# Pairs of tiles between the stages of a gated block, filler matmuls in TensorE's waits, and weight splits placed later

### What is the reference?

```python
x = x + tanh(g_xattn[0]) * smooth_quant_expert(layernorm(x), fside, ctx)   # stage a: SmoothQuant int8, silu(gate) * up, SmoothQuant down
x = x + tanh(g_ffn[0]) * hadamard_ffn(layernorm(x), w_up, w_down)          # stage b: fwht, row quantisation, ternary weights, relu^2
x = x + tanh(g_xattn[1]) * attention(layernorm(x), ctx, Wq, bq, Wk, bk)    # stage c: q, k from ctx, softmax(q k^T), layernorm(x) @ P
x = x + tanh(g_ffn[1]) * moe(layernorm(x), ...)                            # stages r, s, d: norm and router, shared expert, 32 routed experts, top 4

def smooth_quant_linear(x, w):                 # stage a, twice
    s = sqrt(max|x| by column / max|w| by column)
    xs, ws = x / s, w * s
    x_scale, w_scale = max|xs| by row / 127, max|ws| by row / 127
    return (round(xs / x_scale) @ round(ws / w_scale).T) * x_scale * w_scale.T
```

### What does the change do?

- Stage a adds its result to X by pairs of tiles, and stage b takes statistics, root and shift by pairs.
- Stage c does the same behind stage b; its transposes and products with the attention matrix are also done pair by pair, on TensorE, ScalarE and VectorE. In the last batch the final additions stand behind both pairs.
- In stage a the row maximum of the first operand is taken before the second operand's columns are scaled; a semaphore (q_scaled) guards the bank that the second scaling reads.
- The four tanh of the gates stand behind the first normalisation. A tanh of a constant column stands at ScalarE's start.
- keep_clock(n) puts n matmuls of 512 bfloat16 columns, whose result nobody reads, ahead of waits of TensorE in batch 0: 115 in all.
- The table of turns is new on all engines. In it the last splits of the shared expert's down weights (s) stand among and behind the last pieces of r and d on ScalarE and VectorE.

Of the table the first and the last line for each engine are shown.

```diff
@@ -39 @@
 TURNS = {
     "PE": (
-        "a21 t1 a18 b2 a2 b4 a2 c1 b2 a2 b2 a2 c1 b2 c1 a2 b1 c1 b1 c1 b2 a4 b1 a2 b1 a2 b1 a2 b1 a1 b1 a1 b1 a1 c1 "
...
-        "b2 c1 b4 c2 b4 c2 b6 c2 b6 c1 b1 c1 b4 c1 b1 c1 b3 c8"
+        "a25 t1 a18 b2 c1 a2 c1 a2 c1 b3 a1 c1 b1 a1 c1 b2 c1 b2 a3 b2 a1 b2 a1 b1 a1 b1 a1 c1 b1 a2 b1 a2 c1 a1 b1 "
...
+        "c1 b1 c2 b1 c1 b1 c8"
     ),
     "ACT": (
-        "a4 t6 a1 t1 a13 s1 a1 t1 a2 t2 a2 t2 a9 b6 a4 b4 c1 b4 c1 b2 c1 b2 a4 b2 a2 b1 a2 b1 a4 b1 a2 b1 a2 c1 a1 "
...
-        "b1 c8 s11 r2 d1 r1 d1 r2 d1 r2 d1 r1 d2 r4"
+        "a4 t2 a17 s1 t6 a2 t4 a13 b6 c3 b4 c1 b2 a5 b2 a1 b1 a1 b1 a3 b1 c1 b1 a2 b1 a1 b2 a1 b1 a1 b1 a2 c2 b1 c1 "
...
+        "b1 r1 c1 r2 c1 r5 b1 r2 b2 c2 b1 c11 s1 r2 s1 d1 s1 r1 d1 s1 r2 s1 d1 s1 r2 d1 s1 r1 s1 d2 s3 r4"
     ),
     "DVE": (
-        "a20 s1 t1 a2 t1 a2 t1 a1 t1 a3 t1 a1 t1 a3 t3 a6 b3 a1 b1 a6 b6 a2 b1 a3 b3 a1 b1 a2 c1 a3 b4 a1 b7 c1 b1 "
...
-        "c1 s3 c1 s2 c1 s1 r3 s2 r1 r2 d1 r1 d1 r2 d1 r2 d1 r1 d2"
+        "a20 s1 a4 t1 a2 t1 a1 t1 a1 t1 a1 t1 a3 t4 a10 b1 a2 b1 a2 b3 a2 b1 a3 b2 a3 c1 b3 a1 c1 b1 a1 b1 a1 b3 a1 "
...
+        "r2 s1 d1 s1 r2 d1 s1 r1 d2 s3"
     ),
     "POOL": (
-        "a3 b1 a3 c1 b1 a1 r1 a1 r1 a1 c1 b1 a2 r2 a1 c1 b1 r2 c1 r2"
+        "a4 b2 a2 c1 a1 b2 c1 a1 r2 a1 c1 a1 b2 a1 c1 r2 a1 b2 c2 r2 c2 r2"
     ),
     "SP": (
-        "a2 c2 a2 c1 a1 r1 a1 c1 r1 s16 r1 s12 r2"
+        "a2 c2 a2 c1 a2 r1 c1 s14 r1 s2 r1 s12 r2"
     ),
 }
@@ -163 @@
         q_inv = sem("q_inv")
+        q_scaled = sem("q_scaled")
         q_magic = sem("q_magic")
@@ -526 @@
                 sp.wait_ge(rows_cleared, 16 * BATCH)
-                sp.wait_ge(a_used, BATCH)
+                sp.wait_ge(a_used, 2 * BATCH)
                 for n, (src, c0, cn) in enumerate(SHARED_PIECES):
@@ -640 @@
                 for b in range(BATCH):
-                    pool.wait_ge(b_var, b + 1)
-                    pool.tensor_tensor(rstd["b"], veps["b"], mhalf4, ALU.pow).then_inc(b_root, 1)
-                    yield
+                    for u in range(0, TPB, 2):
+                        pool.wait_ge(b_var, 2 * b + u // 2 + 1)
+                        pool.tensor_tensor(rstd["b"][:, u:u + 2], veps["b"][:, u:u + 2], mhalf4[:, u:u + 2],
+                                           ALU.pow).then_inc(b_root, 1)
+                        yield
 
...
                 for b in range(BATCH):
-                    pool.wait_ge(c_var, b + 1)
-                    pool.tensor_tensor(rstd["c"], veps["c"], mhalf4, ALU.pow).then_inc(c_root, 1)
-                    yield
+                    for u in range(0, TPB, 2):
+                        pool.wait_ge(c_var, 2 * b + u // 2 + 1)
+                        pool.tensor_tensor(rstd["c"][:, u:u + 2], veps["c"][:, u:u + 2], mhalf4[:, u:u + 2],
+                                           ALU.pow).then_inc(c_root, 1)
+                        yield
 
@@ -687 @@
             act.wait_ge(const_in, 16)
-            act.wait_ge(gates_in, 64)
-            act.activation(tg[:, 0:1], gates[:, 0:1], ACT.Tanh)
-            act.activation(tg[:, 2:3], gates[:, 1:2], ACT.Tanh)
-            act.activation(tg[:, 1:2], gates[:, 2:3], ACT.Tanh)
-            act.activation(tg[:, 3:4], gates[:, 3:4], ACT.Tanh).then_inc(tanh_ready, 1)
+            act.activation(tg[:, 0:1], tab[:, 0:1], ACT.Tanh)
+            act.drain()
+
+            def gates_tanh():
+                act.wait_ge(gates_in, 64)
+                act.activation(tg[:, 0:1], gates[:, 0:1], ACT.Tanh)
+                act.activation(tg[:, 2:3], gates[:, 1:2], ACT.Tanh)
+                act.activation(tg[:, 1:2], gates[:, 2:3], ACT.Tanh)
+                act.activation(tg[:, 3:4], gates[:, 3:4], ACT.Tanh).then_inc(tanh_ready, 1)
 
@@ -733 @@
                                        scale=rstd["a"][:, t:t + 1]).then_inc(a_xn, 1)
+                        if b == 0 and t == TPB - 1:
+                            gates_tanh()
                         yield
@@ -832 @@
                 for b in range(BATCH):
-                    act.wait_ge(b_nb, b + 1)
                     for t in range(TPB):
+                        act.wait_ge(b_nb, 2 * b + t // 2 + 1)
                         act.activation(xnB[:, t, :], xtile(TPB * b + t), ACT.Identity, bias=nb["b"][:, t:t + 1],
@@ -892 @@
                         yield
-                    act.wait_ge(c_nb, b + 1)
-                    for t in range(TPB):
-                        if t >= 2:
-                            act.wait_ge(c_xnT, TPB * b + t - 1)
-                        act.activation(xnC[:, t % 2, :], xtile(TPB * b + t), ACT.Identity, bias=nb["c"][:, t:t + 1],
-                                       scale=rstd["c"][:, t:t + 1]).then_inc(c_xn, 1)
-                        yield
-                        if t >= 1:
-                            act.wait_ge(c_xnT, TPB * b + t)
-                            act.activation(xnCT[:, :, (t - 1) * P:t * P], bank[6 + (t - 1) % 2].rearrange("p (j t) -> p j t", j=DC),
+                    for u in range(0, TPB, 2):
+                        act.wait_ge(c_nb, 2 * b + u // 2 + 1)
+                        for t in (u, u + 1):
+                            if t >= 2:
+                                act.wait_ge(c_xnT, TPB * b + t - 1)
+                            act.activation(xnC[:, t % 2, :], xtile(TPB * b + t), ACT.Identity, bias=nb["c"][:, t:t + 1],
+                                           scale=rstd["c"][:, t:t + 1]).then_inc(c_xn, 1)
+                            yield
+                        for t in (u, u + 1):
+                            act.wait_ge(c_xnT, TPB * b + t + 1)
+                            act.activation(xnCT[:, :, t * P:(t + 1) * P], bank[6 + t % 2].rearrange("p (j t) -> p j t", j=DC),
                                            ACT.Copy).then_inc(c_xT, 1)
                             yield
-                    act.wait_ge(c_xnT, TPB * (b + 1))
-                    act.activation(xnCT[:, :, (TPB - 1) * P:], bank[6 + (TPB - 1) % 2].rearrange("p (j t) -> p j t", j=DC),
-                                   ACT.Copy).then_inc(c_xT, 1)
-                    yield
 
@@ -1038 @@
 
+            def keep_clock(n):
+                for i in range(n):
+                    pe.matmul(bank[5], tab[:, 0:P // 2].bitcast(BF16), tab[:, 0:2 * P].bitcast(BF16),
+                              start=(i == 0), stop=(i == n - 1))
+
             def stage_a():
                 for b in range(BATCH):
+                    if b == 0:
+                        keep_clock(20)
                     pe.wait_ge(a_fside_in, 16 * (b + 1))
@@ -1047 @@
                         yield
+                    if b == 0:
+                        keep_clock(5)
                     pe.wait_ge(a_xn, TPB * (b + 1))
@@ -1057 @@
                         yield
+                    if b == 0:
+                        keep_clock(6)
                     pe.wait_ge(q_s, 2 * b + 1)
...
                     yield
+                    if b == 0:
+                        keep_clock(20)
                     for t in range(2 * TPB):
                         pe.wait_ge(q_magic, 16 * b + t + 1)
+                        if t == 1:
+                            pe.wait_ge(q_scaled, b + 1)
                         if t >= 2:
@@ -1086 @@
                         yield
+                    if b == 0:
+                        keep_clock(14)
                     pe.wait_ge(a_act, b + 1)
...
                         yield
+                    if b == 0:
+                        keep_clock(10)
                     pe.wait_ge(q_s, 2 * b + 2)
...
                     yield
+                    if b == 0:
+                        keep_clock(18)
                     for u in range(TPB):
@@ -1127 @@
             def rows_in(b, t):
+                if b == 0 and t == 0:
+                    keep_clock(22)
                 pe.wait_ge(b_xn, TPB * b + t + 1)
@@ -1283 @@
                         yield
-                    for t in range(TPB):
-                        pe.wait_ge(c_xn, TPB * b + t + 1)
-                        if t < 2:
-                            pe.wait_ge(c_pT, TPB * b + t + 3)
-                        else:
-                            pe.wait_ge(c_xT, TPB * b + t - 1)
-                        for j in range(DC):
-                            last = pe.transpose(bank[6 + t % 2][:, j * P:(j + 1) * P], xnC[:, t % 2, j * P:(j + 1) * P], ident)
-                        last.then_inc(c_xnT, 1)
-                        yield
-                    for t in range(TPB):
-                        if t < 2:
-                            pe.wait_ge(c_xT, TPB * b + t + 3)
-                        else:
-                            pe.wait_ge(c_done, TPB * b + t - 1)
-                        for j in range(DC):
-                            last = pe.matmul(bank[6 + t % 2], xnCT[:, j, t * P:(t + 1) * P], probT[:, j, :],
-                                             start=(j == 0), stop=(j == DC - 1))
-                        last.then_inc(c_mix, 1)
```

(121 more changed lines are left out.)

### Where does the old version spend its time?

How to read it: one execution, slowest core, us unless ns; L and a number is a source line. 1 busy time by engine, 2 the same in 40 slices (tenths; PEclk the granted TensorE clock), 3 DMA queues, 4 the chain that set the end, 5 groups by cost and what they waited for, 6 DMA issues and landing times.

```text
span 1246.6 us, 16334 instructions
## 1 busy us (share of the span) xinstructions
PE 1113.1 (89%) x6419; PEld 667.1 (54%) x6436; DVE 801.9 (64%) x1411; ACT 588.3 (47%) x887; POOL 165.1 (13%) x163
## 2 busy tenths in 40 slices
PE   3549889789899787999999999999999999999993
PEld 2325445445454343444444446777778778775441
DVE  4577887988988954532441234676676676773765
ACT  3745765884777753530220223555555555552210
POOL 0000010000000000000057600000000000001776
PEclk8669899899898988999999999999999999999997
DMA  8150140116004207470035572999999999984776
GB/s 327 54 185 18 35 152 18 34 67 254 18 1 139 81 34 193 157 324 1 1 144 207 194 216 72 295 290 309 310 302 302 302 273 283 279 209 163 224 225 206
DMA packets 181388, 215.03 MB, mean 172 GB/s; under 512 B 90816, under 2 KB 126272, under 8 KB 180800
## 3 DMA queue, kind: packets, MB, share of 16 engines
q1 hardware_dynamic: 171072, 180.43, 48.2%
q0 software_dynamic: 10240, 33.56, 8.2%
HBM read 125.62 MB, written 67.37 MB: 155 GB/s over the span
## 4 chain that ended last, share of the span: by engine, by line
PE 68%; DVE 13%; ACT 5%; DMA 5%; DVEq 3%; POOL 3%; issue 2%; SPq 1%; ACTq 0%; POOLq 0%
PE banks L1381 20%; PE banks L1334 13%; PE banks L1393 10%; PE banks L1359 7%; PE banks L1168 4%; PE banks L1302 3%; DMA rows_mem<-expert_rows,small_u 2%; POOL rows_mem L680 2%; PE banks L1143 2%; DVE small L1467 2%; PE banks L1190 2%; PE banks L1038 1%; ACT arena L713 1%; DVE small L1431 1%; DVEq L1466 1%
## 5 line engine op out<-in xcount | busy, mean ns | idle before, releaser
L1381 PE MATMUL banks<-rows_mem,arena 128*128 128x256 f16 (+1 forms) x2304 | 256.8, 273 | 1.0 <-issue 1.0
L1381 PEld LDWEIGHTS banks<-rows_mem,arena 128*128 128x128 f16 (+1 forms) x2304 | 234.4, 106 | 25.7 <-issue 1.2
L1334 PE MATMUL banks<-rowsT_mem,arena 128*128 128x512 f16 x924 | 203.6, 381 | 0.4 <-DVE arena L1771 0.4
L1334 PEld LDWEIGHTS banks<-rowsT_mem,arena 128*128 128x128 f16 x924 | 90.5, 98 | 110.9 <-issue 2.4
L680 POOL DMA_INDIRECT rows_mem<-expert_rows,small_u x64 | 71.8, 1122 | 454.6 <-DMA expert_rows<-arena 435.4
L1393 PE MATMUL banks<-arena 128*128 128x512 f16 (+1 forms) x576 | 129.7, 379 | 0.4 <-DVE arena L1938 0.4
L1359 PE MATMUL banks<-arena 128*128 128x512 f16 x528 | 114.8, 379 | 0.1
L949 ACT ACTIVATE arena<-banks 128x512 f32<-128x512 f32 x44 | 26.2, 595 | 173.8 <-PE banks L1334 173.8
L1006 ACT ACTIVATE arena<-banks 128x256 f32<-128x256 f32 (+1 forms) x96 | 36.7, 382 | 129.4 <-PE banks L1381 127.5
L1393 PEld LDWEIGHTS banks<-arena 128*128 128x128 f16 (+1 forms) x576 | 56.2, 98 | 61.9 <-issue 0.8
L1771 DVE SCALAR_TENSOR_TENSOR arena<-banks,arena 128x512 f32<-128x512 f32 x44 | 30.4, 690 | 90.5 <-ACT arena L949 89.4
(11 more groups left out here) (200 smaller groups left out, 1553.4 us busy)
## 6 DMA issues: line engine op xcount, KB each, us to landing
dispatched_rows<-arena SPq DMA_DIRECT2D x4, 4096.0 KB, 15.8
expert_rows<-arena SPq DMA_DIRECT2D x32, 512.0 KB, 5.6
rows_mem<-in_L_ffn_w_gate_dram SPq DMA_DIRECT2D x16, 704.0 KB, 6.5
rows_mem<-in_L_ffn_w_up_dram SPq DMA_DIRECT2D x16, 704.0 KB, 7.7
arena<-in_L_ffn_w_gate_dram SPq DMA_DIRECT2D x16, 704.0 KB, 5.8
arena<-in_L_ffn_w_up_dram SPq DMA_DIRECT2D x16, 704.0 KB, 7.4
shared_pairs<-arena SPq DMA_DIRECT2D x3, 2816.0 KB, 24.3
rows_mem<-in_L_ffn_w_down_dram SPq DMA_DIRECT2D x16, 512.0 KB, 4.6
```

Of the source, the lines that this page charges most:

```text
L1334: last = pe.matmul(bank[gate_bank(b, c) + w], wt[:, wp, j, c * P:(c + 1) * P], XRT[:, b, xp, j, :], start=(n == 0 and j == 0), stop=(n == ...
L1381: last = pe.matmul(bank[2 + c][0:fn, w * CAP:(w + 1) * CAP], wt[:, wp, j, f0:f0 + fn], erT[s][:, xp, j, :], start=(n == 0 and j == 0), sto ...
```

### How long did it take before?

| | |
|---|---|
| time, median of 3 runs (lowest to highest) | 1247.81 us (1244.06 to 1250.76) |
| the profiled execution | 1248.44 us, span of its trace 1246.6 us |
| TensorE (PE) busy | 1113.1 us, 89% of the span |
| PE busy, 0 to 93 us | 41.5 us |
| PE busy, 93 to 468 us | 326.0 us |
| PE busy, 468 to 500 us | 24.8 us |
| PE busy, 620 to 1200 us | 577.7 us |
| VectorE (DVE), ScalarE (ACT), GpSimd (POOL) busy | 801.9, 588.3, 165.1 us |

### What happened to the run time?

The kernel needs nearly the same time, 0.49% less.

The changed kernel takes 1242.85 us, median of 7 runs (1237.51 to 1245.50), against 1248.73 us before, also of 7 runs; the ratio is 0.9951, 95% interval 0.9928 to 0.9974. It is faster by about 6 us, where 27.6 were forecast; the profiled execution took 1241.76 us.

| point | before, us | after, us | lead, us |
|---|---|---|---|
| stage a's first tiles added to X (before: all four, after: a pair) | 80.4 | 74.8 | 5.6 |
| first Hadamard transposes on TensorE | 87.0 | 94.5 | -7.5 |
| last addition of the Hadamard stage | 469.4 | 466.5 | 2.9 |
| last addition of the attention | 496.3 | 483.2 | 13.1 |
| router's last matmul | 533.9 | 527.0 | 6.9 |

What follows compares the result with a forecast made beforehand. TensorE was taken as nearly full after about 500 us, so an earlier end of the first part counts. Gains 3.4 + 2.2 + 4 + 5 + 6 + 7 = 27.6 us gave 1220 us, range 1203 to 1240.

Steps and rivals of the forecast that it cites:

- the start: Start of stage a: tanh behind the first normalisation saves 3.4 us, first operand's row maximum before the second scaling 2.2 us.
- the hand-over by pairs: First part: adding and normalising by pairs, instead of after all four tiles, hands over about 4 us earlier.
- the clock: TensorE, 30 to 62 us and the next 31: 115 filler matmuls should hold 2.4 GHz, counted as 5 us.
- the middle: From 93 to 468 us TensorE idles about 49 us; handing over by pairs, attention included, may win 6.
- the end: Down splits ahead of the last normalisations, their loads and splits on the chain from 482 to 495 us: gain 7 us.
- The rival in the forecast: If the clock stays low, 115 fillers cost 58 us, more than their waits: 1262 us; chance of slower 0.10.

### Why the forecast of 1220 us was too low

The sum of 27.6 us had six terms: 3.4 and 2.2 for the start, 4 for the hand-over by pairs, 5 for the clock, 6 for the middle, 7 for the end. The direction was right and the size wrong, 5.9 us. The main cause: up to the last addition of the Hadamard stage, pairs and new order cost 3.0 us where 10 were counted as a gain, and the fillers cost 3.5 where 5 were. So of the 20.6 us counted up to that point, 2.9 arrived there (466.5 us against 469.4).

- **Pairs and middle, +10 forecast, -3.0 measured at that point.** With pairs and the new order but no fillers, and the old start, the last Hadamard addition came at 472.4 us, 3.0 later than before. The forecast priced the shorter addition and never read what the table puts behind it. The first pair is in X at 74.8 us (before: four tiles at 80.4), yet ScalarE begins the Hadamard normalisation at 85.8, before at 86.0, since batch 1's statistics, normalisation and columns come first. Without the last 22 fillers the Hadamard stage's first transposes came at 88.1 us and its first product, the rotation, at 99.3 (before: 87.0 and 92.0). With batch 0's Hadamard work put first at that one place, also without the 22, the transposes came at 83.6 but the rotation at 102.4, and the time was 1235.83 us against 1233.75 with the place as it was. TensorE's idle time from 93 to 468 us, which the forecast wanted to fill, is 47.8 us after and 49 before: work was moved between batches.
- **Clock, +5 forecast, a loss of 3.5 us measured at that point.** The granted clock rose from 0.61 to 0.72 from 30 to 62 us, and that bought nothing: with all 115 fillers out the last Hadamard addition came at 463.0 us, with the first 93 of them at 463.5, with all at 466.5. The kernel without any took 1238.74 us, 4.1 less than with all, though the intervals of the two ratios overlap (0.9908 to 0.9952, 0.9928 to 0.9974). In that stretch ScalarE is busy 25.95 of the 32 us, as before (25.99), and TensorE, beside its fillers, still waits 9.3 us for ScalarE and VectorE. The Trainium skill (TensorE: Matmul & The Clock Gate, "What's actually happening") says that the throttled state is the default and activity releases it; the trace agrees, and here the higher clock was worth nothing, as TensorE waited for other engines. The last 22 fillers stood behind operands that were ready and held the chain for 6.67 us. Cut to 8 columns each, at an equal count of instructions, they put the last Hadamard addition at 462.9 us, 3.6 earlier, and the kernel at 1239.74 us, 3.1 less (intervals overlap here too). The rival in the forecast, fillers longer than the waits they stand in, was real for these 22; its other half, a clock that stays low for all 115, was not.
- **Start, +5.6 forecast, +9.4 measured there.** Without fillers the last Hadamard addition came at 463.0 us with the new start and at 472.4 with the old one. With the tanh and the row maximum put back, the kernel without the 22 fillers took 10.4 us more. In the old order the same two edits gave 1.3 us (1246.80 us, ratio 0.9991, interval 0.998 to 1.0003), as ScalarE was held by sums until 32.5 us; the one trace of that run, 4.5 us below its median, has the last Hadamard addition 3.4 us earlier than before. So the term was mis-sized, because the forecast took the start and the order for separable.
- **End, +7 forecast, about +3 measured, by another mechanism.** The forecast said that down loads and splits held up the last normalisations. With the new place of the splits alone the kernel became 2.8 us slower (1251.20 us, ratio 1.0027, interval 1.001 to 1.0045), and the attention ended at 496.0 us, as before. What brought the attention's end forward is the attention by pairs: 16.7 us from the last Hadamard addition to its end, before 26.9, so 10.2 gained; it is 16.7 too with all the splits put back ahead of the norm. Then 6.2 were lost up to the router's last matmul (43.8 us in place of 37.6), as splits and norm now share ScalarE and VectorE with the first shared products, which wait 5.0 us for VectorE (0.4 before), and 1.3 more up to the down products. The splits had to go somewhere: with all of them ahead of the norm the changed kernel took 1252.20 us. That the term's sign was right is luck in part: the wait that it named was not the one that ended the attention.

Added up to the last Hadamard addition: 9.4 - 3.0 - 3.5 for the fillers (466.5 less 463.0) = 2.9. Behind it: 10.2 - 6.2 - 1.3 = 2.7. Together 5.6, the lead at the down products, which the rest keeps. The parts are not additive in general: the start's 9.4 and 1.3 show it. Not settled is which piece of the new order costs the 3.0 us; pairs were not run in the old order.

### What carries over to other kernels?

In a kernel with a fixed order, price an earlier hand-over at the next engine's start, not at the producer's end: read in the new order what stands between. Before fillers for the clock are put in, check that the wait is longer than they are and that TensorE sets the pace behind it: here the last 22 ran on when their operands were ready, and the others gained nothing. Before a piece is moved off a chain, move it alone: here the splits filled waits of the old order, and their new place alone cost 2.8 us.

### What did the runs show of the hardware that was not expected?

TensorE stops among the router's short matmuls, for nothing that the profile shows: 2.06 us before (24 of 192 matmuls left), 2.81 after (12 left), 2.78 without fillers (26 left). The place goes by the number of instructions ahead: with the last 22 fillers out there was no stop, and with 22 of 8 columns in their place it was back at the same matmul, for 2.23 us. With only the splits moved, and TensorE's stream untouched, it stayed at the same matmul in both orders (24 and 12 left); with the start alone, which gives that stream four waits more, it came two matmuls earlier than before (26 left). It costs more than itself: the granted clock from 520 to 530 us was 0.76 after and 0.66 with the thin fillers, 1.00 without the stop. From the router's first matmul to the first down product it took 35.9 us with the thin fillers and 31.0 without any of the 22, and these two kernels differ by 6.0 us (1239.74 against 1233.75). The kernels before and after both have the stop, so it doesn't explain their difference; that the one without the 22 fillers lacks it is luck, about two thirds of its 9.1 us.

The Trainium skill (Runtime: NRT & Kernel Launch, "Instruction fetch mechanics") says that an engine's instructions are fetched in blocks of 256 and that the cost of crossing a boundary is mostly hidden. With 115 matmuls fewer ahead, the stop came 14 matmuls earlier in the router, so 129 matmuls earlier counted from the start of the stream; at a weight load and a matmul each that is an estimated 258 instructions, near that page's block. So a fetch that falls behind fits, but is argued and not shown. If it is one, it isn't hidden here: the measured 2.1 to 2.8 us decide. By that block, again an estimate, two boundaries would fall into the router's 384 instructions in the kernels that stop, and one in those that don't.
